# The first mixture's experts in 128-row blocks with stationary rows, weights split once per expert by GpSimd

## The diff under test

- Blocks have 128 rows, 79 of them. Rows are stationary and weights move: per block 24 up matmuls of 352 columns (4 chunks, 2 sides, 3 passes), 3 more transposes for the hidden rows, 9 down matmuls of 512 columns.
- The weights of an expert are loaded once into four raw buffers, seven pieces each (4 of 704 columns, 3 of 512), and split once, into a ring of three experts. GpSimd does both the rounding copy and the subtraction for experts 1 to 15; ScalarE and VectorE do expert 0.
- The routing stage scatters the normalised rows themselves (64 indirect DMAs of 128 rows of 2 KB) into a DRAM tensor in slot order, in place of the 64 scatters of indices. Its padding is zeroed in the feed-forward stage (10 DMAs, 20.7 MB).
- Blocks load and store their rows with plain DMAs on ScalarE's queue.
- The second attention gathers the four result rows of each token by slot (64 indirect DMAs of GpSimd, six tiles of buffers) where it loaded them in order before. Its loops over groups and the loop over blocks are unrolled.

```diff
@@ feed_forward
+            sp.wait_ge(zeros_made, 1)
+            for b in range(0, k.route0.blocks, ZERO_BLOCKS):
+                n = min(ZERO_BLOCKS, k.route0.blocks - b)
+                sp.dma_start(k.route0.sorted[b * P:(b + n) * P, :].rearrange("(b p) n -> p b n", p=P),
+                             zeros[:, :, :].to_broadcast([P, n, D])).then_inc(k.zeroed, 16)
@@ mixture_first_route
+            for t in range(TILES):
+                if t >= BACK0:
+                    sp.wait_ge(sorted_out[t % BACK0], 16 * TOP0 * (t // BACK0))
+                sp.dma_start(fetched[t % BACK0], r.rows[t * P:(t + 1) * P, :]).then_inc(fetched_in[t % BACK0], 16)
...
-            routing_scatter(pool, r, w)
+            pool.wait_ge(k.zeroed, 16 * ZEROS0)
+            pool.wait_ge(w.slot_ready, 1)
+            for t in range(TILES):
+                pool.wait_ge(fetched_in[t % BACK0], 16 * (t // BACK0 + 1))
+                for c in range(TOP0):
+                    pool.indirect_dma_start(r.sorted, bass.IndirectOffsetOnAxis(
+                        ap=r.slot[:, t, c:c + 1].bitcast(U32), axis=0), fetched[t % BACK0], None)\
+                        .then_inc(sorted_out[t % BACK0], 16)
@@ mixture_first_experts
+        def _(sp):
+            for e in range(E0):
+                if e >= RING0:
+                    free = sp.value_load(r.done[0:1, e - RING0:e - RING0 + 1], min_val=FIRST, max_val=nb + FIRST)
+                    sp.wait_ge(down_mm, free)
+                for s in range(PARTS0):
+                    i = e * PARTS0 + s - RAW0
+                    if i >= PARTS0:
+                        sp.wait_ge(split, FIRST + i - PARTS0 + 1)
+                    elif i >= 0:
+                        sp.wait_ge(first_rest, i + 1)
...
+        def _(pool):
...
+            for e in range(1, E0):
+                for s in range(PARTS0):
+                    came, part, rest = piece(e, s)
+                    came_in(pool, e, s)
+                    pool.tensor_copy(part, came).then_inc(cut, 1)
+                    pool.wait_ge(cut, (e - 1) * PARTS0 + s + 1)
+                    pool.tensor_tensor(rest, came, part, ALU.subtract).then_inc(split, 1)
...
+            def up_rows(b, i):
+                pe.wait_ge(rows_rest, b + 1)
+                if b >= 2:
+                    pe.wait_ge(gated, b - 1)
+                if b == 0:
+                    pe.wait_ge(first_rest, PARTS0)
+                needed = pe.value_load(r.split[0:1, b:b + 1], min_val=FIRST, max_val=FIRST + PARTS0 * (E0 - 1))
+                pe.wait_ge(split, needed)
+                for c in range(KC):
+                    for side in range(2):
+                        for p, (w, x) in enumerate(PASSES):
+                            mm = pe.matmul(ps_u[b % 2][:, side, 0:MID0], rowsT[b % 2][x][:, c, :],
+                                           up[w][:, bass.ds(i, 1), c, side * MID0:(side + 1) * MID0]
+                                           .rearrange("p a n -> p (a n)"),
+                                           start=(c == 0 and p == 0), stop=(c == KC - 1 and p == len(PASSES) - 1))
+                mm.then_inc(up_mm, 1)
...
+            for b in range(nb):
+                turn_hidden(b)
+                if b + 1 < nb:
+                    then = place_of(b + 1)
+                    up_rows(b + 1, then)
+                down_rows(b, i)
+                if b + 3 < nb:
+                    turn(b + 3)
+                i = then
@@ attention_second
-            combine_load(sp, cb, 0)
...
+            def gather(t):
+                if t >= CAME2:
+                    pool.wait_ge(combined, t - CAME2 + 1)
+                for c in range(TOP0):
+                    pool.indirect_dma_start(came[t % CAME2][:, c, :], None, r.result, bass.IndirectOffsetOnAxis(
+                        ap=r.slot[:, t, c:c + 1].bitcast(U32), axis=0)).then_inc(came_in[t % CAME2], 16)
+
+            for t in range(CAME2 - 1):
+                gather(t)
+            for g in range(GROUPS):
                 norm_gpsimd(pool, k, norm, g)
+                for t in range(CAME2 - 1 + g * GT, min(CAME2 - 1 + (g + 1) * GT, TILES)):
+                    gather(t)
```

More of the change, by code:

```diff
@@ L854 @@
 E1, TOP1, MID1 = 8, 2, 256
-MC1 = MID1 // P
+MC0, MC1 = -(-MID0 // P), MID1 // P
+PARTS0 = KC + MC0
+RING0, RAW0 = 3, 4
+PAST = 40
+ZERO_BLOCKS = 8
+ZEROS0 = -(-((TOKENS * TOP0 + E0 * (P - 1)) // P) // ZERO_BLOCKS)
+BACK0 = 4
 PIECE1 = KC * MID1
@@ L864, with __init__ @@
 class Routing:
-    def __init__(self, k, name, experts, top, block):
-        self.name, self.experts, self.top, self.block = name, experts, top, block
+    def __init__(self, k, name, experts, top, block, ring=None):
+        self.name, self.experts, self.top, self.block, self.ring = name, experts, top, block, ring
         self.blocks = (TOKENS * top + experts * (block - 1)) // block
@@ L881, in __init__ @@
         self.rows = nc.dram_tensor(f"{name}_rows", (TOKENS, D), F32).ap()
-        self.map = nc.dram_tensor(f"{name}_map", (self.slots, 1), I32).ap()
-        self.result = nc.dram_tensor(f"{name}_result", (TOKENS * top + self.slots, D), F32).ap()
+        if ring:
+            self.place = k.sb(f"{name}_place", [P, self.blocks], I32)
+            self.split = k.sb(f"{name}_split", [P, self.blocks], I32)
+            self.done = k.sb(f"{name}_done", [P, experts], I32)
+            self.sorted = nc.dram_tensor(f"{name}_sorted", (self.slots, D), F32).ap()
+            self.result = nc.dram_tensor(f"{name}_result", (self.slots, D), F32).ap()
+        else:
+            self.token = k.sb(f"{name}_token", [P, self.columns], I32)
+            self.back = k.sb(f"{name}_back", [P, self.columns], I32)
+            self.result = nc.dram_tensor(f"{name}_result", (TOKENS * top + self.slots, D), F32).ap()
 def carver(flat):
@@ L922, in __init__ @@
         self.slotf = k.sb(f"{n}_slotf", [P, TILES, r.top])
-        self.past = take("past", [P, r.blocks, e])
+        self.past = take("past", [P, min(r.blocks, PAST), e])
         self.expertf = k.sb(f"{n}_expertf", [P, r.blocks])
@@ L926, in __init__ @@
         self.iota_b = k.sb(f"{n}_iota_b", [P, r.blocks, 1])
[L927 to L932, removed]
+        if not scatter:
             self.tile_id = k.sb(f"{n}_tile_id", [P, TILES, 1])
@@ L1027, in routing_slots @@
         steps.settle()
-    steps.note(v.tensor_scalar(w.counti[:, :], w.count[:, :], float(r.block - 1), None, ALU.add))
+    if r.ring:
+        steps.note(v.tensor_scalar(w.counti[:, :], w.count[:, :], 1.0, float(r.block - 1), ALU.max, ALU.add))
+    else:
+        steps.note(v.tensor_scalar(w.counti[:, :], w.count[:, :], float(r.block - 1), None, ALU.add))
     steps.settle()
@@ L1041, in routing_slots @@
     steps.note(v.tensor_tensor(w.first[:, 0, :], w.end[:, :], w.blocks[:, :], ALU.subtract))
-    steps.note(v.tensor_tensor(w.past[:, :, :], w.iota_b[:, :, :].to_broadcast([P, r.blocks, e]),
-                               w.end[:, :].rearrange("p (a e) -> p a e", a=1).to_broadcast([P, r.blocks, e]),
-                               ALU.is_ge))
+    for b in range(0, r.blocks, PAST):
+        some = slice(b, min(b + PAST, r.blocks))
+        n = some.stop - b
+        steps.note(v.tensor_tensor(w.past[:, 0:n, :], w.iota_b[:, some, :].to_broadcast([P, n, e]),
+                                   w.end[:, :].rearrange("p (a e) -> p a e", a=1).to_broadcast([P, n, e]),
+                                   ALU.is_ge))
+        steps.settle()
+        steps.note(v.tensor_reduce(w.expertf[:, some], w.past[:, 0:n, :], AX.X, ALU.add))
+        steps.settle()
     steps.note(v.tensor_tensor(w.place[:, :, :], rank, w.before[:, :, :], ALU.add))
@@ L1453, in combine_vector, with ring_tables @@
[L1453 to L1468 removed]
+def ring_tables(v, steps, r, w):
+    steps.settle()
+    steps.note(v.tensor_scalar(r.split[:, :], r.expert[:, :], float(PARTS0), float(FIRST), ALU.mult, ALU.add))
+    steps.note(v.tensor_scalar(r.done[:, :], w.end[:, :], float(FIRST), None, ALU.add))
+    steps.note(v.tensor_scalar(r.place[:, :], r.expert[:, :], 11.0, None, ALU.mult))
+    steps.settle()
+    steps.note(v.tensor_scalar(r.place[:, :], r.place[:, :], 5, None, ALU.logical_shift_right))
+    steps.settle()
+    steps.note(v.scalar_tensor_tensor(out=r.place[:, :], in0=r.place[:, :], scalar=-float(r.ring), in1=r.expert[:, :],
+                                      op0=ALU.mult, op1=ALU.add))
+    steps.settle()
@@ L1874, in _ @@
                 down(g)
-            pe.wait_ge(w.map_ready, 1)
-            pe.transpose(ps_r[:, 0:r.columns], w.mapf[:, :], k.ident[0:r.columns, 0:r.columns])\
-                .then_inc(w.map_turned, 1)
 def mixture_first_experts(k, d):
-    def fetch(sp):
-        for n in "qkvo":
-            sp.dma_start(k.raw2[n][:, :, :], row_chunks(d["w2" + n])).then_inc(k.raw2_in, 16)
-    experts(k, d, k.route0, MID0, True, fetch)
+    r, n, nb = k.route0, "m0e", k.route0.blocks
+    BUFS = 3
+    WIDE = MC0 * P
@@ new lines, in mixture_first_experts @@
```

(178 more changed lines are left out.)

388 lines of the change are left out of this document (53 added, 335 removed).

## What the kernel has to compute

```python
scores = jax.nn.softmax(xt @ Wg.T, axis=-1)            # 16 experts in 4 sets, the best 2 sets stay open
topi = jax.lax.top_k(masked, 4)[1]                     # 4 experts for each token
h = jax.nn.silu(einsum('td,eid->eti', xt, W1)) * einsum('td,eid->eti', xt, W3)   # 352 hidden
expert_out = jnp.einsum('eti,edi->etd', h, W2)
y = jnp.einsum('etd,te->td', expert_out, combine)      # combine holds the 4 weights of each token
z = jax.nn.silu(xt @ Ws1.T) * (xt @ Ws3.T) @ Ws2.T     # shared experts, in the routing stage
return y + z
```

## Baseline

| | us |
|---|---|
| median of 3 runs | 2269.86 |
| lowest, highest | 2269.61, 2272.22 |
| the profiled execution | 2272.31, span 2270.5 |
| experts' stage of the first mixture, first gather to last result copy | 1095 to 1753 |
| second mixture's experts | 2067 to 2225 |

### Its profile

How to read it: one execution, slowest core, us unless ns; L and a number is a source line. 1 busy time by engine, 2 the same in 40 slices (tenths; PEclk the granted TensorE clock), 3 DMA queues, 4 the chain that set the end, 5 groups by cost and what they waited for, 6 DMA issues and landing times. The chain is left out here.

```text
span 2270.5 us, 31520 instructions
## 1 busy us (share of the span) xinstructions
PE 1959.5 (86%) x10735; PEld 1615.6 (71%) x10735; DVE 1323.2 (58%) x2362; ACT 886.6 (39%) x1724; POOL 521.1 (23%) x566
## 2 busy tenths in 40 slices
PE   3998889579999979999699999999998499855991
PEld 2665657358888855767599999999998377625881
DVE  5766475564443453542367766667765687574555
ACT  2435344432222232211356555555554233342331
POOL 4310100250000000037233343433342000002552
PEclk9798898889999999999899999999999699977996
DMA  4200000100000021000666666666663420053446
GB/s 126 75 0 0 0 0 1 61 19 19 19 37 0 0 89 66 1 1 1 223 246 234 232 244 243 247 244 232 233 244 128 187 115 0 25 198 125 139 137 240
DMA packets 62752, 251.62 MB, mean 111 GB/s; under 512 B 12480, under 2 KB 15936, under 8 KB 53344
## 3 DMA queue, kind: packets, MB, share of 16 engines
q1 hardware_dynamic: 36736, 172.52, 21.8%
q0 software_dynamic: 25952, 78.27, 9.6%
HBM read 203.22 MB, written 47.53 MB: 110 GB/s over the span
## 5 line engine op out<-in xcount | busy, mean ns | idle before, releaser
L1402 PE MATMUL m0e_ps_u<-m0e_rowsT,m0e_up_part 128*128 128x256 f32 (+1 forms) x1128 | 317.3, 281 | 5.4 <-DVE m0e_rowsT_rest L1338 5.4
L1402 PE MATMUL m0e_ps_u<-m0e_rowsT,m0e_up_part_rest 128*128 128x256 f32 (+1 forms) x1128 | 318.5, 282 | 0.0
L1402 PE MATMUL m0e_ps_u<-m0e_rowsT_rest,m0e_up_part 128*128 128x256 f32 (+1 forms) x1128 | 317.4, 281 | 0.0
L1402 PEld LDWEIGHTS m0e_ps_u<-m0e_rowsT,m0e_up_part 128*128 128x128 f32 (+1 forms) x1128 | 204.1, 181 | 7.9 <-issue 5.8
L1402 PEld LDWEIGHTS m0e_ps_u<-m0e_rowsT_rest,m0e_up_part 128*128 128x128 f32 (+1 forms) x1128 | 204.2, 181 | 2.4
L1402 PEld LDWEIGHTS m0e_ps_u<-m0e_rowsT,m0e_up_part_rest 128*128 128x128 f32 (+1 forms) x1128 | 203.9, 181 | 0.0
L1332 DVE TENSOR_TENSOR m0e_up_part_rest<-x,m0e_up_part 128x704 fp32r<-128x704 f32 x188 | 166.9, 889 | 47.0 <-ACT m0e_up_part L1278 43.1
L1247 POOL DMA_INDIRECT m_result<-m0e_y,m0e_put x94 | 96.8, 1030 | 249.2 <-DVE m0e_y L1369 234.8
L1278 ACT CAST m0e_up_part<-x 128x704 fp32r<-128x704 f32 x188 | 146.0, 778 | 16.8 <-DMA m0e_down<-in_m_down 16.8
L140 POOL TENSOR_TENSOR norm_rstd<-norm_var_eps,minus_half 128x4 f32<-128x4 f32 x21 | 21.3, 1015 | 570.5 <-DVE norm_var_eps L104 446.0
L718 DVE TENSOR_TENSOR h<-ps_p,h 128x512 f32<-128x512 f32 x128 | 88.4, 691 | 105.7 <-PE ps_p L829 103.7
(11 more groups left out here) (365 smaller groups left out, 4925.6 us busy)
## 6 DMA issues: line engine op xcount, KB each, us to landing
x<-in_m_up SPq DMA_DIRECT2D x47, 1408.0 KB, 6.2
m0e_down<-in_m_down SPq DMA_DIRECT2D x47, 768.0 KB, 8.8
x<-m_result SPq DMA_DIRECT2D x16, 1024.0 KB, 8.5
ff_raw<-in_ff SPq DMA_DIRECT2D x8, 1024.0 KB, 4.8
m_rows<-a SPq DMA_DIRECT2D x8, 1024.0 KB, 5.8
m_y<-m_result SPq DMA_DIRECT2D x16, 512.0 KB, 9.4
m_raw<-in_m_up SPq DMA_DIRECT2D x8, 512.0 KB, 5.0
m_raw<-in_m_down SPq DMA_DIRECT2D x8, 512.0 KB, 5.4
```

Source lines behind the costliest of these rows:

```text
L1402: mm = pe.matmul(ps_u[m][0:size, side, :], up_parts[q][w][:, a, first:first + size], rowsT[x][:, a, :], start=(a == 0 and p == 0), stop=(a ...
```

## Forecast, written ahead of the run

The prediction took TensorE as the limit in the experts' stage. From 2270 us it took 80 off for the blocks and added 8 for GpSimd and 10 for the second attention: 2208 us, 2175 to 2250 in 8 of 10 cases.

## Timing with the edit

The kernel now needs 4.9% less time.

The changed kernel took 2160.63 us (median of 4 runs, 2158.95 to 2161.92), the kernel before 2270.16 us beside it. The ratio is 0.9514, with a 95% interval of 0.9499 to 0.9529: 109.5 us less. The profiled execution has a span of 2157.1 us.

A forecast was written before the change was run, and what follows sets the result against it.

The forecast's parts named there:

- main mechanism (padding): Experts' stage: 79 new blocks take 561 us, 80 us less than before, most of it padding that goes.
- the price of a block: Experts' stage: 0.44 ns a column and 0.18 us a transpose make 7.0 us, with a little waiting 7.1 us.
- the waits for GpSimd: Experts' stage: GpSimd's splits take 23 us against 32 us of matmuls; experts with few blocks outrun it, 8 us added.
- the second attention: Its start: the first four tiles need 16 gathers, 20 us and a landing; with the next group 10 us more.
- the start of the experts' stage: Before it, row scatters end before the shared experts do and zeroing falls into idle DMA time: nothing added for either.
- The way to a slower kernel: Experts' stage: GpSimd at half speed beside busy VectorE, 45 us an expert, bounds it; kernel near 2325 us; slower 0.10.

## Looking back

### Why the prediction was wrong on the size, and what the time is made of

The main cause of the 109.5 us is padding. The experts' stage runs a fixed number of blocks that must do for any input: as many as the 8192 rows fill, and 15 more, since blocks of 16 experts can be part-filled. That is 12,032 rows with blocks of 256 and 10,112 with blocks of 128, and TensorE is busy all the time in both. Given 15 more blocks, and so the old number of rows, the changed kernel took 2262.7 us and gave 102.0 of the 109.5 us back. The kernel before, cut to the 40 blocks that hold rows, took 2173.5 us with nothing else of the change. Those are 10,240 rows, 128 more than the changed kernel's, which makes 6.8 of the 12.9 us between the two. So the first run leaves 7.6 us for all the rest of the change and the second 6.1 us.

The prediction had 62 us less (2208 us, 2175 to 2250). Direction, limit (TensorE) and main mechanism (padding) were right. The time was 47 us less than forecast and 14 us below the range, since the sizes of four terms all erred to one side: the price of a block (29 us, of which the slower first blocks took 6 back), the waits for GpSimd (8), the second attention (10.6) and the start of the experts' stage (5.2), 47 us together.

- **The price of a new block** was put at 7.1 us and was 6.73 us, worth 29 us over 79 blocks. (The first blocks ran slower, with waits and a granted clock of 0.98 between 1106 and 1200 us, which took about 6 us of it back.) This is the step of the prediction that failed by the most. Two prices, one per column and one per transpose, were fitted to the busy time of two stages, 13.63 us for a block before and 3.78 us for one of the second mixture. But the second mixture's blocks contain a wait. Its up product is 12 matmuls of 0.12 us, too short to hide the way through the hidden rows, so TensorE stands still before the down product. The trace of the kernel before shows it (start us, us):

```profile
2150.00 0.28 PE L2490 MATMUL m1e_ps_u<-m_up_rest,m1e_rowsT 128*128 x1
2150.45 0.47 PE L2509 MATMUL m1e_ps_d<-m_down,m1e_hidT 128*128 x1 [0.17 <-DVE m1e_hidT_rest L2446]
...
2152.34 0.38 PE L2500 MATMUL m1e_ps_h<-ident,m1e_hid 128*128 128x128 f32 x2
...
2156.21 0.38 PE L2500 MATMUL m1e_ps_h<-ident,m1e_hid 128*128 128x128 f32 x2
```

  The down product starts 0.45 us after the last matmul of the up product, where 0.12 is usual: 0.33 us of a block of 3.87 us are lost, and the matmuls' records cover half of that, so busy time counts it as work. The fit put it down to transposes, 0.18 us each (0.107 measured), and made a column too cheap, 0.44 ns (0.457 measured). With 3.54 us for the second mixture's block (3.87 less 0.33) the same fit gives 0.46 ns and 0.12 us, and 6.8 us for the new block in place of 7.0. The 0.1 us added on top for waiting did not come: in the new block the up product lasts 3.9 us and hides that way, and the down product follows at the usual distance. Where nothing hides it, in the last block of the stage, the way from the hidden rows' transposes to the down product took 1.74 us. A block read off the timeline of the changed kernel:

```profile
1502.93 0.32 PE L1755 MATMUL m0e_ps_u<-m0e_up_rest,m0e_rowsT 128*128 x1
1503.10 0.40 PE L1777 MATMUL m0e_ps_d<-m0e_down,m0e_hidT 128*128 x1
1503.33 0.39 PE L1777 MATMUL m0e_ps_d<-m0e_down,m0e_hidT_rest 128*128 x1
...
1505.15 0.60 PE L1738 MATMUL m0e_ps_t<-ident,m0e_rows 128*128 128x128 f32 x4
1505.59 0.49 PE L1768 MATMUL m0e_ps_h<-ident,m0e_hid 128*128 128x128 f32 x3
1505.90 0.42 PE L1755 MATMUL m0e_ps_u<-m0e_up,m0e_rowsT 128*128 x1
...
1509.82 0.39 PE L1777 MATMUL m0e_ps_d<-m0e_down,m0e_hidT 128*128 x1
```

  Starts lie 0.16 us apart at 352 columns, 0.23 us at 512, and 7 transposes take 0.75 us with the change to the next product. That is 3.9 + 2.05 + 0.75 = 6.7 us.

- **The form itself** (rows stationary, weights moving) was nearly neutral. The prediction had put most of the gain down to padding, and that held. Per 128 rows the up product fell from 36 starts of 0.119 us to 24 of 0.16 us, 0.4 us less, and the transposes grew from 0.40 to 0.75 us. 0.08 us a block are left, 6 us over the stage.
- **Waits for GpSimd** were put at 8 us and were none. GpSimd rounds each weight to fp32r and subtracts the rounded value, once per expert. The subtractions were read correctly (11 us an expert, measured 10.7); the copies were put at up to as much again and took 4.9 us, so an expert cost 15.6 us and not 23. With each copy and subtraction made twice, the kernel took 2201.7 us: 41 us more for 234 us of work, 32.6 us of it in five waits of TensorE. The Trainium skill, "GPSIMD Engine Reference", section Engine selection, states that GpSimd is about two times slower than VectorE with two inputs and roughly at line rate with one. The traces agree: 1705 ns against VectorE's 892 for the same subtraction, 772 ns for the copy against ScalarE's 778.
- **The second attention** was put at 10 us more, for its gathers of the result rows by slot. From the last result copy of the stage before to the attention's first transposes it was 0.6 us less (37.9 against 38.5 us). The gathers' part was nearly right: 27.1 us until the first normalisation, where loads in order and sums took 18.9. What the prediction left out is the end of the stage before: the last scatters left at 1755.5 us and the next stage began 10.3 us later, while after the last plain store of the changed kernel it began 3 to 4 us later. That the last DMA's kind is the reason was not tested by itself.
- **The start of the experts' stage** was counted as unchanged, and its first product began 5.2 us earlier (1106.3 against 1111.5 us): the map's way back at the end of the routing stage is gone (2 us), and the first rounding of weights starts at 1096.5 and not at 1104.1 us. That this is because the first expert's weights now come in seven pieces is read from the trace and was not tested.
- **The way to a slower kernel**, GpSimd at half the speed beside a busy VectorE, did not come, because the change takes the competition away: after the first expert every operation of VectorE left in the stage reads an operand from PSUM. Where seven VectorE subtractions with both inputs in SBUF were put back into each block (and seven copies on ScalarE), beside GpSimd, the kernel took 2328.5 us; with GpSimd's splits of experts 3 to 15 cut to one column it was 2205.9 us. The Trainium skill, "SBUF — State Buffer", section Who interferes with whom, states that a VectorE instruction with two SBUF inputs contends with a GpSimd instruction that reads SBUF, and one with at most one SBUF input, outside the 2-port perf modes, does not. The runs agree: GpSimd's copy of 704 columns took 772 ns beside operations that read PSUM and 1215 ns where the subtractions were put back, and VectorE's own copies out of PSUM took 0.68 us with and without GpSimd beside them, while its subtractions slowed.

The relief of the other engines and of DMA is no gain by itself here, but a condition for the small blocks. With 2.1 MB of weights loaded at every 128-row block the DMA engines stood at a share of 1.00 and the kernel took 2281.7 us, more than before. With copies and subtractions at every block by ScalarE and VectorE, and next to none on GpSimd, it took 45 us more than the changed kernel.

### What to carry to other kernels

Where a stage runs a fixed number of padded blocks and TensorE is never idle, count rows first: block size times the bound on blocks, before and after, times the price of a row read from a steady window. The room for part-filled blocks, one less than there are experts, shrinks with the block: 15 x 256 rows against 15 x 128 here. Then ask what the smaller block asks of the others, per row: weights loaded or split for each block cost twice as much with half the block.

A price fitted to a neighbouring stage carries that stage's waits along, and busy time counts part of a short wait as work. Take the price from the distance of starts in the timeline, on VectorE too, and look for the gaps between the groups.

Before moving elementwise work to GpSimd, look at what VectorE reads while it runs.

### What the runs showed of the hardware

- GpSimd and VectorE slow each other when VectorE subtracts with both inputs in SBUF. VectorE's subtractions of 704 columns started 0.80 us apart alone and 1.17 us on average beside GpSimd's splits, those of 512 columns 0.60 and 0.90; its copies out of PSUM stayed at 0.60. GpSimd's copy of 704 columns went from 772 to 1215 ns and its subtraction from 1705 to 2089 ns.
- A short instruction does not escape it. Beside VectorE's back-to-back subtractions GpSimd's copies of a single column took 0.90 us on average, where the shortest took 0.18, and VectorE kept its 0.80 us:

```profile
L1629 POOL CAST m0e_up<-m0e_raw 128x1 fp32r<-128x1 f32 x28 | 25.1, 896 | 135.0 <-DMA m0e_raw<-in_m_up 135.0
```

- fp32r matmuls with a new stationary operand each started 0.119 us apart at 256 columns, 0.160 at 352 and 0.23 at 512, at a granted clock of 1.00. From 256 to 352 columns that is 0.43 ns a column, near the 0.417 ns of 2.4 GHz. What is left over is about 0.013 us a matmul (0.160 us less 0.147 for 352 columns at 2.4 GHz).
- The DMA engines at a share of 1.00 moved 378 GB/s over 200 us, packets of 8 KB for the added weights and of 2 to 2.8 KB for the rest mixed. The changed kernel's own transfers, in packets of 2 to 2.8 KB, took a share of 0.50 for 155 GB/s, where the kernel before, in packets of 4 to 11 KB, took 0.67 for 239 GB/s.
- Shares of the DMA engines did not add up: 5.9 us for the added loads and 3.4 us for the rest were expected to make 9.3 us a block, and 8.46 us was measured.
